# Gating weights through a hyperbolic tangent, and the norms' inverse square root by Newton steps on VectorE

## The chip, the cores and the metric

The kernel runs on one core of one Trainium2 chip. The metric is the device time of one execution in microseconds (us): the median of the runs of a kernel. The kernel before was timed three times: 3077.75, 3078.51 and 3079.79 us. A difference of 0.2% is 6 us.

## The reference

Two blocks follow one another on an input of 8 samples with 32 x 32 positions (1024 tokens) and 64 channels. Block 0 mixes by a Fourier-domain convolution, block 1 by a deformable convolution (a gather of four corners for 8 groups of 9 taps). After each comes the same kind of mixture of experts: every token goes to the two best of eight experts, weighted by a softmax over these two. A layernorm without affine terms stands before each of the four parts. What the change touches:

```python
def _L1_ffn_ref(x, Wg, bg, W1, b1, W2, b2):      # _L0_ffn_ref is the same
    gate_logits = xf @ Wg + bg
    top_w, top_i = jax.lax.top_k(gate_logits, TOP_K)          # TOP_K = 2
    top_w = jax.nn.softmax(top_w, axis=-1)
    w_dense = jnp.sum(jax.nn.one_hot(top_i, E, dtype=xf.dtype) * top_w[..., None], axis=1)
    for e in range(E):
        h = jax.nn.gelu(xf @ W1[e] + b1[e], approximate=False)
        out = out + w_dense[:, e:e + 1] * (h @ W2[e] + b2[e])

def _ln_t(v, eps=1e-05):                          # _ln_c has eps=1e-06
    m = jnp.mean(v, axis=-1, keepdims=True)
    s = jnp.var(v, axis=-1, keepdims=True)
    return (v - m) / jnp.sqrt(s + eps)

x = x + _L0_conv_ref(_ln_c(x), ...)
t = t + _L0_ffn_ref(_ln_t(t), ...)
x = x + _L1_conv_ref(_ln_c(x), ...)
t = t + _L1_ffn_ref(_ln_t(t), ...)
```

## The kernel before, in words

Each engine has a program of its own, written out by hand, and semaphores order the engines against each other. The input X stays on the chip. A first stage of about 460 us does the Fourier convolution for all samples. Then the samples go one after another, in a loop of seven rounds (`Fori(0, B - 1)`) with a part ahead of it and a part behind it.

**One round, in the order in which TensorE, VectorE and ScalarE go through it.** The work on a sample is cut into 8 tiles of 128 tokens for the deformable convolution (`interpolate`, two tiles a call), and into two chunks of 512 tokens for the experts. A round does: `expert_tokens` (the normalized tokens are turned, channels to partitions), `interpolate` of tiles 2 and 3, `experts` of layer 0 for both chunks of the next sample, `interpolate` of tiles 4 and 5, `samples` of the next sample (offsets, weights, indices and the corner table), `interpolate` of tiles 6 and 7, `experts` of layer 1 for chunk 0, `interpolate` of tiles 0 and 1 of the next sample, and `experts` of layer 1 for chunk 1. Ahead of the loop stand `experts` of layer 0 for sample 0 (both chunks), its `samples` and tiles 0 and 1; behind it tiles 2 to 5, chunk 0, tiles 6 and 7, and chunk 1 of the last sample. So `experts` goes over 32 chunks in all.

**`experts`, one chunk.** TensorE multiplies the 8 experts' first weights in 16 pieces r (`hidden`, L545; three PSUM banks), ScalarE takes each through Gelu (L868), TensorE multiplies by the second weights in 4 steps q (`second`, L561), ScalarE adds the bias (Identity, L873), TensorE turns the result back to tokens (`to_tokens`, L570), and VectorE multiplies by the gating weights and adds up (L1199, L1205). `hidden(r)` waits until Gelu r - 3 has freed its bank; `to_tokens(q)` waits for Identity q.

**The gating** (`gates`, L1158) is VectorE's: it scales the logits, ranks the experts by comparisons, subtracts the largest logit (L1177, signal `f_dl`) and marks the first two (`rank`). ScalarE takes the differences through Exp (L864), always ahead of Gelu piece 8 of a chunk, and signals `f_ex`. VectorE then masks (L1180), sums (L1181), takes the reciprocal (L1182) and multiplies (L1183).

**The norm** (`norm`, L1125) is a chain of small and middling VectorE steps over 8 tiles (both halves of a sample) or 4 (one half): mean, difference, squares, their sum, variance plus eps (L1136), reciprocal (L1137). VectorE then waits for ScalarE, which takes the square root (`root`, L835, line L838), and multiplies twice (L1139, L1140). `chain` makes each step wait for the one before it. There are 33 norms. Three stand ahead of the loop (the first expert norm; the sample norm before `samples(0)`; an expert norm before tiles 0 and 1). Four stand in each round: the sample norm between tiles 4 and 5; an expert norm of half 0 between tiles 6 and 7; one of half 1 ahead of `experts` of chunk 0, whose root ScalarE takes ahead of Gelu piece 2 (`early`); and one of both halves behind the gating of chunk 1 (`meanwhile`), whose root ScalarE takes ahead of Gelu piece 14 (`late`). Two stand behind the loop, each straight ahead of the chunk that reads it.

**Tables of ScalarE.** A program that builds the kernel puts an ACT_TABLE_LOAD ahead of a function that is not in the table loaded last; the profile gives it the line of that function.

**GpSimd** does nothing but the gathers: some 24 indirect DMAs per tile into a ring that holds two tiles. It goes on to tile t + 2 when VectorE has staged its indices (`stage`, L1318), which happens behind VectorE's work on tile t. VectorE's products L1360 wait for the gathers' signal (`landed`, L407).

Of the kernel before, what the change touches and what calls it, by code (L numbers as in the profile page):

```python
# [32 lines left out]
I32 = mybir.dt.int32  # L33
ALU = mybir.AluOpType
ACT = mybir.ActivationFunctionType
# [5 lines left out]
T = N // P  # L41
# [27 lines left out]
MAX_SCALE = 6.0  # L69
ROUND = 1.5 * 2.0 ** 23  # L70
TWO_PI_HI, TWO_PI_LO = 6.28125, 2.0 * np.pi - 6.28125
EPS_CHANNEL, EPS_TOKEN = 1e-6, 1e-5
# [4 lines left out]
W_GROUPS = (slice(0, V_COLS), slice(V_COLS, G_COL), slice(G_COL, W_COLS))  # L77
CONV_LINKS, GATE_LINKS, SUM_LINKS, PREP_LINKS, NORM_LINKS, MASK_LINKS = 16, 10, 4, 24, 7, 3

# [25 lines left out]
def build(nc, x, conv, ffns, dcn, const, tables, out):  # L105
    ctx = ExitStack()
    with ctx:
# [3 lines left out]
        def sem(name):  # L111
            return ctx.enter_context(nc.semaphore(name))
# [103 lines left out]
        XN, xc = XX[:, :, 0:C], XX[:, :, C:]  # L216
        stat = two(2, T)
        lg, rank = two(T, E), two(T, E)
# [23 lines left out]
        def bank(n, width=512):  # L242
# [22 lines left out]
        c_link, r_link = sem("c_link"), sem("r_link")  # L265
        f_link, f_var, f_std, f_xn, f_xnT = (sem("f_link"), sem("f_var"), sem("f_std"), sem("f_xn"),
                                             sem("f_xnT"))
        f_logits, f_dl, f_ex, f_hid, f_h, f_y, f_ymul, f_x = (sem("f_logits"), sem("f_dl"), sem("f_ex"), sem("f_hid"),
# [3 lines left out]
        e_max, e_maxT, e_top, e_all, e_link = sem("e_max"), sem("e_maxT"), sem("e_top"), sem("e_all"), sem("e_link")  # L272
        p_link, p_var, p_std, p_xn, p_xnT, p_xt = (sem("p_link"), sem("p_var"), sem("p_std"), sem("p_xn"),
                                                   sem("p_xnT"), sem("p_xt"))
        p_d, p_dcp, p_v, p_vcp, p_sig, p_frac, p_abs, p_hat, p_done = (
# [475 lines left out]
        def _(act):  # L751
# [82 lines left out]

            def root(var, std, count, halves, by):  # L835
                act.wait_ge(var, count + by)
                part = stat[:, 1, tiles_of(halves)]
                nc.scalar.activation(part, part, ACT.Sqrt).then_inc(std, by)  # L838

            def expert_root(m, halves=(0, 1)):  # L840
                root(f_var, f_std, m, halves, len(halves))

            def sample_root(b):
                root(p_var, p_std, b, (0, 1), 1)

            def expert_tokens(c, halves=(0, 1)):
# [4 lines left out]

            def experts(c, layer, chunks, early=None, late=None):
                pairs = 4 * len(chunks)
                done = 2 * c + chunks[0]
                for q in range(pairs + 1):
                    for r in range(4 * q, 4 * q + 4) if q < pairs else ():
                        n = r // 4 % 4 * 4 + r % 2 * 2 + r // 2 % 2
                        if r == 2 and early:
                            early()
                        if r in (8, 24):  # L860
                            chunk = chunks[r // 16]
                            act.wait_ge(f_dl, 2 * c + chunk + 1)
                            part = tiles_of((chunk,))
                            nc.scalar.activation(ex[:, part], lg[:, part], ACT.Exp).then_inc(f_ex, 1)  # L864
# [48 lines left out]

            def interpolate(first, pairs, ends=False, between=None):
                def pair(tile0, last_pair):
                    for s in range(2):
                        tile = tile0 + s
                        if s == 1 and between:
                            between()
# [15 lines left out]
            sample_root(0)  # L935
            samples(0)
            pick_tables(0)
            for p in range(PARTS):
                rows_of(0, p)
            expert_root(2)  # L940
# [15 lines left out]
            expert_root(4 * B, (0,))  # L956
# [3 lines left out]
            expert_root(4 * B + 1, (1,))  # L960
            expert_tokens(2 * B - 1, (1,))
# [4 lines left out]
        def _(dve):  # L966
# [157 lines left out]

            def norm(nth, b, halves, eps, var, std, done, count, by):  # L1125

                link, links = chain(dve, n_link, NORM_LINKS * nth)
                part = tiles_of(halves)
                xb, mean, deviation, centered, xn = at(X, b)[:, part], stat[:, 0, part], stat[:, 1, part], xc[:, part], XN[:, part]
                tile = [P, part.stop - part.start, C]  # L1130
# [12 lines left out]
            def expert_norm(nth, m, b, halves=(0, 1)):  # L1143

                norm(nth, b, halves, EPS_TOKEN, f_var, f_std, f_xn, m, len(halves))

            def sample_norm(nth, b):
                norm(nth, b, (0, 1), EPS_CHANNEL, p_var, p_std, p_xn, b, 1)

# [8 lines left out]
            def gates(u, chunk):  # L1158
# [341 lines left out]
```

## Time and profile before

| | |
|---|---|
| median of three runs | 3078.51 us |
| the profiled execution | 3077.29 us, its span 3075.5 us |
| mean granted clock of TensorE over the span | 0.896 of full speed |
| TensorE matmuls busy | 2348.7 us (76%) |
| VectorE busy | 1975.6 us (64%) |
| GpSimd busy | 1643.5 us (53%) |
| ScalarE busy | 1050.3 us (34%) |
| table loads of ScalarE | 160, 1.283 us each |

The profile comes from one execution. Its lists give, for each instruction, the start in us from the span's start, the duration, and in square brackets the time in which the engine sat idle before it, with the instruction that ended this idle time. Engines are PE (TensorE matmul), PEld (its weight load), DVE (VectorE), ACT (ScalarE), POOL (GpSimd) and SP; a q behind a name is that engine's sequencer. L868 is line 868 of the kernel. In a group, `x63` counts instructions.

### The profile page before, as it was taken

The numbers are of one execution on the slowest core, as the hardware profiler recorded it, in microseconds if no ns is written. First come the engines' busy times: TensorE is split into PE (matmuls) and PEld (weight loads), VectorE is DVE, ScalarE is ACT, GpSimd is POOL, SyncE is SP. The second block draws the span as 40 slices with busy tenths as digits, with TensorE's granted clock in tenths as the row PEclk, the third lists the DMA queues.
The fourth block names the chain that finished last, engine by engine and source line by source line (L and its number), as shares of the span: only waits on it lengthen the run. The fifth ranks groups of instructions, "written<-read, shape, count | busy, mean of one in ns | idle before, by whom it ended". The sixth has DMA issues, their size and how long they took to land.

```text
span 3075.5 us, 69459 instructions
## 1 busy us (share of the span) xinstructions
PE 2348.7 (76%) x21314; PEld 1764.1 (57%) x21314; DVE 1975.6 (64%) x3274; ACT 1050.3 (34%) x1549; POOL 1643.5 (53%) x1539
## 2 busy tenths in 40 slices
PE   3666596477868896888688868886888688868867
PEld 2333242375746675667566756675667566766745
DVE  6999416643675568556855685568556855685635
ACT  1333005214234433443344424442443244424223
POOL 0000002377656766675666666756776667665771
PEclk9878797678989998999899989998999899989979
DMA  4100110212211221122112211221122212221110
GB/s 108 41 27 27 45 55 1 68 46 50 90 38 41 51 89 41 42 51 89 41 43 49 89 44 40 51 80 45 45 50 71 62 43 49 60 69 38 47 47 17
DMA packets 81279, 159.89 MB, mean 52 GB/s; under 512 B 41663, under 2 KB 46189, under 8 KB 78685
## 3 DMA queue, kind: packets, MB, share of 16 engines
q0 software_dynamic: 49056, 99.65, 13.1%
q1 hardware_dynamic: 22592, 50.90, 4.7%
q10 hardware_dynamic: 9134, 3.81, 0.7%
q8 instruction: 178, 2.92, 0.4%
q14 instruction: 319, 2.61, 0.3%
HBM read 122.80 MB, written 31.46 MB: 50 GB/s over the span
## 4 chain that ended last, share of the span: by engine, by line
PE 55%; DVE 17%; issue 14%; ACT 8%; POOL 2%; POOLq 2%; DMA 1%; DVEq 1%; ACTq 0%; SPq 0%
PE psum L667 14%; PE psum L684 13%; PE psum L561 8%; PE psum L545 5%; PE psum L507 4%; PE psum L648 3%; ACT arena L868 2%; POOL arena L422 2%; PE psum L532 2%; ACT L868 2%; PE psum L570 2%; ACT L864 1%; ACT arena L873 1%; PE psum L533 1%; PE psum L526 1%
## 5 line engine op out<-in xcount | busy, mean ns | idle before, releaser
L422 POOL DMA_INDIRECT arena<-corner_table,arena x1519 | 1622.8, 1068 | 895.0 <-issue 582.7
L1360 DVE TENSOR_TENSOR arena<-arena 128x1152 f32<-128x1152 f32 x448 | 582.3, 1354 | 146.1 <-POOLq L407 98.6
L667 PE MATMUL psum<-ident,arena 128*128 128x128 f32 x4608 | 585.2, 282 | 67.2 <-DVE arena L1360 65.6
L684 PE MATMUL psum<-arena 128*128 128x128 f16 x9216 | 549.5, 223 | 62.0 <-issue 53.7
L684 PEld LDWEIGHTS psum<-arena 128*128 128x128 f16 x9216 | 542.0, 99 | 72.0 <-issue 71.3
L667 PEld LDWEIGHTS psum<-ident,arena 128*128 128x128 f32 x4608 | 526.7, 147 | 89.8 <-issue 89.6
L868 ACT ACTIVATE arena<-psum,biasT,w1scale 128x512 f32<-128x512 f32 x512 | 357.5, 779 | 39.7 <-PE psum L545 37.8
L912 ACT ACTIVATE arena<-psum 128x384 f16<-128x384 f32 x192 | 94.1, 490 | 800.8 <-PE psum L637 788.5
L545 PE MATMUL psum<-XT,w_high 128*128 128x512 f16 x512 | 207.9, 406 | 124.3 <-ACT arena L868 103.7
L561 PE MATMUL psum<-arena,w 128*64 128x512 f32 x1024 | 275.0, 662 | 0.0
L395 POOL MEMSET arena<- 128x16128 f32 x1 | 13.5, 13540 | 477.5 <-DVE scaling L1415 477.5
L1199 DVE TENSOR_TENSOR arena<-psum,arena 128x512 f32<-128x512 f32 x128 | 87.8, 691 | 228.1 <-PE psum L570 223.8
L1333 DVE TENSOR_SCALAR arena<-arena,pixel 128x1152 f16<-128x1152 f16 x512 | 225.3, 515 | 3.5 <-ACT arena L912 3.5
L545 PEld LDWEIGHTS psum<-XT,w_high 128*128 128x128 f16 x512 | 51.0, 100 | 277.3 <-ACT arena L868 195.8
L545 PE MATMUL psum<-XT,w_low 128*128 128x512 f16 x512 | 206.9, 404 | 0.0
L926 ACT ACTIVATE arena<-psum 128x512 f32<-128x512 f32 x128 | 76.5, 597 | 349.2 <-PE psum L667 349.2
L497 PE MATMUL psum<-arena 128*128 128x512 f32 x256 | 124.5, 649 | 74.5 <-issue 74.5
L1368 DVE TENSOR_TENSOR arena<-psum,arena 128x384 f32<-128x384 f32 x192 | 101.0, 553 | 81.7 <-PE psum L684 77.2
L561 PEld LDWEIGHTS psum<-arena,w 128*64 128x64 f32 x1024 | 67.8, 149 | 141.3 <-issue 108.2
L618 PE MATMUL psum<-arena,ones_all 128*128 128x504 f32 x16 | 16.1, 1113 | 168.8 <-DVE arena L1300 168.8
L873 ACT ACTIVATE arena<-psum,biasT 128x512 f32<-128x512 f32 x128 | 87.9, 687 | 165.4 <-PE psum L561 165.4
L507 PE MATMUL psum<-arena 128*128 128x512 f32 x256 | 113.2, 606 | 33.1 <-DVE arena L1069 33.1
(224 smaller groups left out, 2931.6 us busy)
## 6 DMA issues: line engine op xcount, KB each, us to landing
corner_table<-arena SPq DMA_DIRECT2D x64, 448.0 KB
arena<-corner_table,arena POOLq DMA_INDIRECT x1519, 3.0
arena<-c_dft SPq DMA_DIRECT2D x16, 1024.0 KB, 4.8
arena<-L_ffn_W ACTq DMA_DIRECT2D x4, 512.0 KB
out_dram<-X SPq DMA_DIRECT2D x8, 256.0 KB, 4.1
w<-L_ffn_W ACTq DMA_DIRECT2D x2, 512.0 KB
arena<-c_taps SPq DMA_DIRECT2D x1, 392.0 KB
wout<-L_conv_out_w ACTq DMA_DIRECT2D x4, 64.0 KB
```

The costliest lines, as they stand in the source:

```text
L422: pool.indirect_dma_start(out=ring[:, slot, k, :], out_offset=None, in_=table_rows_of[parity], in_offset=bass.IndirectOffsetOnAxis(ap=ista ...
L497: mm = nc.tensor.matmul(to, dft[:, s, r, i, :], XL[:, :, i, :], start=(i == 0), stop=(i == T - 1))
L507: mm = nc.tensor.matmul(bank(4 + s), dft[:, s, r, j, :], spectrum[:, j, :], start=(r == 0 and j == 0), stop=(r == 1 and j == T - 1))
L545: mm = nc.tensor.matmul(P_HID[r % HBANKS], w1[part][:, layer, e, half * P:(half + 1) * P], XT16[:, chunk * 512:(chunk + 1) * 512], start=( ...
L561: mm = nc.tensor.matmul(P_YT[q % 2][r % 2 * C:(r % 2 + 1) * C], w2[:, layer, 2 * e + half, :], hid[:, r % HIDS], start=(half == 0), stop=( ...
L667: mm = nc.tensor.matmul(P_TA[g // 4][:, g % 4 * P:(g % 4 + 1) * P], prod[:, slot, k, :], ident[:, :], start=(k == 0), stop=(k == K - 1), i ...
L684: mm = nc.tensor.matmul(P_PICK[p][:, k * P:(k + 1) * P], onehot[:, i, p * PCOLS + k * P:p * PCOLS + (k + 1) * P], tab16[:, part, g, i, :], ...
L868: nc.scalar.activation(hid[:, r % HIDS], P_HID[r % HBANKS], ACT.Gelu, scale=w1scale[:, 3, layer:layer + 1], bias=biasT[:, 2 * E * layer + ...
L873: nc.scalar.activation(ytc[:, (q - 1) % 2], P_YT[(q - 1) % 2], ACT.Identity, bias=biasT[:, at_:at_ + 1]).then_inc(f_yc, 1)
L1333: done = V.tensor_scalar(onehot[:, i, :], rows16.rearrange("p a n -> p (a n)"), pixel[:, i:i + 1], None, ALU.is_equal)
L1360: V.tensor_tensor(prod[:, slot].rearrange("p k (q c) -> p (k q) c", q=4), ring[:, place].rearrange("p k (q c) -> p (k q) c", q=4), weights ...
L1368: V.tensor_tensor(to, P_PICK[p].rearrange("p (n c) -> p n c", c=GC), weights(g * K + p * KP, KP), ALU.mult).then_inc(x_weighted, 1)
```

## The change

In `gates` and `experts`, Exp becomes Tanh of half the difference. The two chosen experts' softmax weights are (1 - t)/2 and (1 + t)/2 with t the tanh of half the (negative) difference of their logits. VectorE masks t by `rank` and sums it as before (the largest logit's own t is 0), then subtracts half the sum from the masked values, and adds 0.5 and masks again. Reciprocal and product become two scalar_tensor_tensor instructions; the count stays.

In `norm`, the reciprocal, the wait for ScalarE and ScalarE's Sqrt go. In their place VectorE makes a first guess of the inverse root from the bits of the variance (one tensor_scalar on the value read as an integer) and takes three Newton steps of three instructions each, every one waiting for the one before it. All calls of `root` on ScalarE go (`expert_root`, `sample_root`, and `early`, `late` and `between` with them), and so do the semaphores f_var, f_std, p_var and p_std. The square roots of the first stage (L773) and of the weights' scaling (L933) stay.

```diff
-CONV_LINKS, ..., NORM_LINKS, MASK_LINKS = 16, 10, 4, 24, 7, 3
+CONV_LINKS, ..., NORM_LINKS, MASK_LINKS = 16, 10, 4, 24, 17, 3
+ROOT_GUESS, ROOT_STEPS = float(0x5F375A86), 3
...
-        stat = two(2, T)
+        stat, inverse = two(2, T), two(2, T)
...
-            def root(var, std, count, halves, by):
-                act.wait_ge(var, count + by)
-                part = stat[:, 1, tiles_of(halves)]
-                nc.scalar.activation(part, part, ACT.Sqrt).then_inc(std, by)
...
-                        if r == 2 and early:
-                            early()
                         if r in (8, 24):
                             chunk = chunks[r // 16]
                             act.wait_ge(f_dl, 2 * c + chunk + 1)
                             part = tiles_of((chunk,))
-                            nc.scalar.activation(ex[:, part], lg[:, part], ACT.Exp).then_inc(f_ex, 1)
-                        if r == 14 and late:
-                            late()
+                            nc.scalar.activation(ex[:, part], lg[:, part], ACT.Tanh, scale=0.5).then_inc(f_ex, 1)
...
-            expert_root(0)
             expert_tokens(0)
...
-                interpolate(b * T + 4, 1, between=lambda: sample_root(b + 1))
+                interpolate(b * T + 4, 1)
                 samples(b + 1)
-                interpolate(b * T + 6, 1, between=lambda: expert_root(4 * b + 4, (0,)))
+                interpolate(b * T + 6, 1)
...
-                experts(2 * b + 2, 1, (0,), early=lambda: expert_root(4 * b + 5, (1,)))
+                experts(2 * b + 2, 1, (0,))
...
-                experts(2 * b + 2, 1, (1,), late=lambda: expert_root(4 * b + 6))
+                experts(2 * b + 2, 1, (1,))
...
                 link(V.tensor_scalar(deviation, deviation, 1.0 / C, eps, ALU.mult, ALU.add))
-                V.reciprocal(deviation, deviation).then_inc(var, by)
-                dve.wait_ge(std, count + by)
-                link(V.tensor_tensor(xn, centered, deviation.unsqueeze(2).broadcast_to(tile), ALU.mult))
-                V.tensor_tensor(centered, centered, deviation.unsqueeze(2).broadcast_to(tile), ALU.mult).then_inc(done, by)
+                link(V.tensor_scalar(root.bitcast(I32), deviation.bitcast(I32), -0.5, ROOT_GUESS, ALU.mult, ALU.add))
+                for _ in range(ROOT_STEPS):
+                    link(V.scalar_tensor_tensor(out=square, in0=root, scalar=-0.5, in1=root, op0=ALU.mult, op1=ALU.mult))
+                    link(V.tensor_tensor(square, square, deviation, ALU.mult))
+                    link(V.scalar_tensor_tensor(out=root, in0=square, scalar=1.5, in1=root, op0=ALU.add, op1=ALU.mult))
+                link(V.tensor_tensor(xn, centered, root.unsqueeze(2).broadcast_to(tile), ALU.mult))
+                V.tensor_tensor(centered, centered, root.unsqueeze(2).broadcast_to(tile), ALU.mult).then_inc(done, by)
...
                 dve.wait_ge(f_ex, u + 1)
                 link(V.tensor_tensor(wtsu, exu, ranku, ALU.mult))
                 link(V.tensor_reduce(out=denu, in_=wtsu, op=ALU.add, axis=AX.X))
-                link(V.reciprocal(denu, denu))
-                link(V.tensor_tensor(wtsu, wtsu, denu.unsqueeze(2).broadcast_to(tiles), ALU.mult))
+                link(V.scalar_tensor_tensor(out=wtsu, in0=denu.unsqueeze(2).broadcast_to(tiles), scalar=-0.5, in1=wtsu,
+                                            op0=ALU.mult, op1=ALU.add))
+                link(V.scalar_tensor_tensor(out=wtsu, in0=wtsu, scalar=0.5, in1=ranku, op0=ALU.add, op1=ALU.mult))
```

## Rows read from the trace of the kernel before

**Rows 1.** The page's chain of work that ended last: shares of the span by engine.

```profile
PE 55%; DVE 17%; issue 14%; ACT 8%; POOL 2%; POOLq 2%; DMA 1%; DVEq 1%; ACTq 0%; SPq 0%
```

**Rows 2.** Groups by line of ScalarE: count, busy us, mean ns, idle us before.

```profile
L868 ACT ACT_TABLE_LOAD x63 | 80.8, 1283 | 1.1
...
L838 ACT ACT_TABLE_LOAD x33 | 42.3, 1283 | 137.2 <-DVE arena L1137 136.7
L864 ACT ACT_TABLE_LOAD x32 | 41.1, 1283 | 0.6
```

**Rows 3.** Timeline of ScalarE around one Exp: start us, duration us, engine, line.

```profile
1364.19 1.28 ACT L864 ACT_TABLE_LOAD   x1
1365.48 0.23 ACT L864 ACTIVATE arena<-arena 128x32 f32<-128x32 f32 x1
1365.73 1.28 ACT L868 ACT_TABLE_LOAD   x1
1367.03 2.78 ACT L868 ACTIVATE arena<-psum,biasT,w1scale 128x512 f32<-128x512 f32 x4
```

**Rows 4.** Timeline of TensorE, three stretches of one round; in brackets the idle before.

```profile
1306.81 0.66 PE L570 MATMUL psum<-ident,arena 128*128 128x128 f32 x4 [2.85 <-ACT arena L873]
...
1310.12 0.66 PE L570 MATMUL psum<-ident,arena 128*128 128x128 f32 x4 [0.79 <-ACT arena L873]
...
1367.86 0.39 PE L545 MATMUL psum<-XT,w_high 128*128 128x512 f16 x1 [2.58 <-ACT arena L868]
...
1393.78 1.94 PE L561 MATMUL psum<-arena,w 128*64 128x512 f32 x8
...
1533.97 0.39 PE L545 MATMUL psum<-XT,w_high 128*128 128x512 f16 x1 [3.00 <-ACT arena L868]
```

**Rows 5.** All waits: who waited for whom, us in total, times, longest us.

```profile
POOL arena L422 <- DVE arena L1318: 290.6, 26, 18.1
...
PE psum L545 <- ACT arena L868: 103.7, 39, 3.0
DVE arena L1360 <- POOLq L407: 98.6, 31, 9.0
...
PE psum L570 <- ACT arena L873: 52.3, 48, 2.8
```

**Rows 6.** Timeline of GpSimd: two gathers that waited for VectorE's staging.

```profile
1336.50 3.91 POOL L422 DMA_INDIRECT arena<-corner_table,arena  x1 [2.48 <-DVE arena L1318]
...
2814.82 3.92 POOL L422 DMA_INDIRECT arena<-corner_table,arena  x1 [13.61 <-DVE arena L1318]
```

**Rows 7.** Timeline of VectorE: first product of three norms, and the wait before it.

```profile
1303.45 0.69 DVE L1139 TENSOR_TENSOR arena<-arena 128x512 f32<-128x512 f32 x1 [3.52 <-ACT arena L838]
...
1422.17 0.69 DVE L1139 TENSOR_TENSOR arena<-arena 128x512 f32<-128x512 f32 x1 [0.27 <-ACT arena L838]
...
1531.86 0.42 DVE L1139 TENSOR_TENSOR arena<-arena 128x256 f32<-128x256 f32 x1 [1.51 <-ACT arena L838]
```

**Rows 8.** Timeline of VectorE: two small linked steps of the gating.

```profile
1366.04 0.19 DVE L1181 TENSOR_REDUCE arena<-arena 128x4 f32<-128x32 f32 x1
1366.26 0.18 DVE L1182 RECIPROCAL arena<-arena 128x4 f32<-128x4 f32 x1
```

**Rows 9.** Line L1136, the variance: duration ns, shortest, median, longest.

```profile
L1136 DVE TENSOR_SCALAR arena<-arena x33: 169/171/368, 461.0 to 3042.1; 128x8 f32<-128x8 f32 x17, 128x4 f32<-128x4 f32 x16
```

**Rows 10.** Timeline of VectorE behind two norms between tiles: its next waits.

```profile
1429.81 5.17 DVE L1360 TENSOR_TENSOR arena<-arena 128x1152 f32<-128x1152 f32 x4 [0.75 <-PE psum L667]
...
1512.74 0.22 DVE L1341 TENSOR_TENSOR X<-X,psum 128x64 f32 x1 [1.45 <-PE psum L648]
```

**Rows 11.** TensorE by stretches: us, busy (instructions), granted clock, DMA share, GB/s.

```profile
1383.00:1387.00 4.00, 1.88 (x12) 1.00 0.36 65
1387.00:1392.00 5.00, 4.53 (x13) 0.66 0.21 52
```

**Rows 12.** Groups by line: the second multiplication, its busy us and mean ns.

```profile
L561 PE MATMUL psum<-arena,w 128*64 128x512 f32 x1024 | 275.0, 662 | 0.0
```

More of the change, by code:

```diff
@@ L77 @@
 W_GROUPS = (slice(0, V_COLS), slice(V_COLS, G_COL), slice(G_COL, W_COLS))
-CONV_LINKS, GATE_LINKS, SUM_LINKS, PREP_LINKS, NORM_LINKS, MASK_LINKS = 16, 10, 4, 24, 7, 3
+CONV_LINKS, GATE_LINKS, SUM_LINKS, PREP_LINKS, NORM_LINKS, MASK_LINKS = 16, 10, 4, 24, 17, 3
 def constants():
@@ L265, in build @@
         c_link, r_link = sem("c_link"), sem("r_link")
-        f_link, f_var, f_std, f_xn, f_xnT = (sem("f_link"), sem("f_var"), sem("f_std"), sem("f_xn"),
-                                             sem("f_xnT"))
+        f_link, f_xn, f_xnT = sem("f_link"), sem("f_xn"), sem("f_xnT")
         f_logits, f_dl, f_ex, f_hid, f_h, f_y, f_ymul, f_x = (sem("f_logits"), sem("f_dl"), sem("f_ex"), sem("f_hid"),
@@ L272, in build @@
         e_max, e_maxT, e_top, e_all, e_link = sem("e_max"), sem("e_maxT"), sem("e_top"), sem("e_all"), sem("e_link")
-        p_link, p_var, p_std, p_xn, p_xnT, p_xt = (sem("p_link"), sem("p_var"), sem("p_std"), sem("p_xn"),
-                                                   sem("p_xnT"), sem("p_xt"))
+        p_link, p_xn, p_xnT, p_xt = sem("p_link"), sem("p_xn"), sem("p_xnT"), sem("p_xt")
         p_d, p_dcp, p_v, p_vcp, p_sig, p_frac, p_abs, p_hat, p_done = (
@@ L833, in _ @@
                           .broadcast_to([3, G])).then_inc(ld_ws, 16)
-            def root(var, std, count, halves, by):
-                act.wait_ge(var, count + by)
-                part = stat[:, 1, tiles_of(halves)]
-                nc.scalar.activation(part, part, ACT.Sqrt).then_inc(std, by)
[L840 to L844, printed above, removed]
             def expert_tokens(c, halves=(0, 1)):
@@ L850, in expert_tokens, with experts @@
                     nc.scalar.activation(XT16[:, cols], P_MISC[half], ACT.Copy, scale=X_SCALE).then_inc(f_x16, 1)
-            def experts(c, layer, chunks, early=None, late=None):
+            def experts(c, layer, chunks):
                 pairs = 4 * len(chunks)
@@ L912, in rows_of, with interpolate @@
                 nc.scalar.activation(rows16[:, p], P_ROWS, ACT.Copy).then_inc(x_rowscp, 1)
-            def interpolate(first, pairs, ends=False, between=None):
+            def interpolate(first, pairs, ends=False):
                 def pair(tile0, last_pair):
@@ L917, in pair @@
                         tile = tile0 + s
-                        if s == 1 and between:
-                            between()
                         for g in range(GP):
@@ L934, in _ @@
             experts(0, 0, (0, 1))
-            sample_root(0)
             samples(0)
@@ L939, in _ @@
                 rows_of(0, p)
-            expert_root(2)
             interpolate(0, 1)
@@ L945, in _ @@
                 experts(2 * b + 1, 0, (0, 1))
-                interpolate(b * T + 4, 1, between=lambda: sample_root(b + 1))
+                interpolate(b * T + 4, 1)
                 samples(b + 1)
-                interpolate(b * T + 6, 1, between=lambda: expert_root(4 * b + 4, (0,)))
+                interpolate(b * T + 6, 1)
                 expert_tokens(2 * b + 2, (0,))
                 pick_tables(b + 1)
-                experts(2 * b + 2, 1, (0,), early=lambda: expert_root(4 * b + 5, (1,)))
+                experts(2 * b + 2, 1, (0,))
                 expert_tokens(2 * b + 2, (1,))
                 interpolate(b * T + 8, 1)
-                experts(2 * b + 2, 1, (1,), late=lambda: expert_root(4 * b + 6))
+                experts(2 * b + 2, 1, (1,))
             interpolate((B - 1) * T + 2, 2)
-            expert_root(4 * B, (0,))
             expert_tokens(2 * B - 1, (0,))
@@ L959, in _ @@
             interpolate((B - 1) * T + 6, 1, True)
-            expert_root(4 * B + 1, (1,))
             expert_tokens(2 * B - 1, (1,))
@@ L1123, in _, with norm @@
             link(reduced)
-            def norm(nth, b, halves, eps, var, std, done, count, by):
+            def norm(nth, b, halves, eps, done, by):
                 link, links = chain(dve, n_link, NORM_LINKS * nth)
@@ L1129, in norm @@
                 xb, mean, deviation, centered, xn = at(X, b)[:, part], stat[:, 0, part], stat[:, 1, part], xc[:, part], XN[:, part]
+                root, square = inverse[:, 0, part], inverse[:, 1, part]
                 tile = [P, part.stop - part.start, C]
@@ L1136, in norm @@
                 link(V.tensor_scalar(deviation, deviation, 1.0 / C, eps, ALU.mult, ALU.add))
-                V.reciprocal(deviation, deviation).then_inc(var, by)
-                dve.wait_ge(std, count + by)
-                link(V.tensor_tensor(xn, centered, deviation.unsqueeze(2).broadcast_to(tile), ALU.mult))
-                V.tensor_tensor(centered, centered, deviation.unsqueeze(2).broadcast_to(tile), ALU.mult).then_inc(done, by)
+                link(V.tensor_scalar(root.bitcast(I32), deviation.bitcast(I32), -0.5, ROOT_GUESS, ALU.mult, ALU.add))
[5 more added lines that the diff above has]
+                V.tensor_tensor(centered, centered, root.unsqueeze(2).broadcast_to(tile), ALU.mult).then_inc(done, by)
                 assert links[0] == NORM_LINKS
             def expert_norm(nth, m, b, halves=(0, 1)):
-                norm(nth, b, halves, EPS_TOKEN, f_var, f_std, f_xn, m, len(halves))
+                norm(nth, b, halves, EPS_TOKEN, f_xn, len(halves))
             def sample_norm(nth, b):
-                norm(nth, b, (0, 1), EPS_CHANNEL, p_var, p_std, p_xn, b, 1)
+                norm(nth, b, (0, 1), EPS_CHANNEL, p_xn, 1)
             def expert_tokens(c, halves=(0, 1)):
```

## The prediction

> **What bounds the kernel now.** I read the chain of work that ended last first [rows 1]: TensorE carries 55% of the span, ScalarE only 8%. So a shorter ScalarE is worth something only where TensorE stands still for it. The groups of ScalarE [rows 2] show what this change can take away there: 32 table loads at Exp, 33 at Sqrt, and 63 at Gelu, of which most bring Gelu's table back behind these two. Then I went to the place of one Exp [rows 3]: from the start of its load to the next Gelu pass 1367.03 - 1364.19 = 2.84 us, two loads and 0.23 us of Exp. TensorE's timeline shows what that costs [rows 4]: hidden piece 11 of the same chunk starts at 1367.86 after 2.58 us of idleness, which a Gelu ended, since its PSUM bank is freed by Gelu piece 8 and that Gelu stood behind the loads. The list of all waits says that this is no single case [rows 5]: TensorE's first multiplication waited 39 times for Gelu, 103.7 us in all. 32 chunks x 2.58 us, and 7 x 3.00 us for the `early` root ahead of Gelu piece 2 (one in each round, [rows 4]), make 103.6 us, so these 39 are the 32 Exps and the 7 early roots, all on TensorE's path. The 48 waits of `to_tokens` for Identity split likewise: 41 x 0.79 + 7 x 2.85 = 52.3 us [rows 4, 5]; the 2.85 is the place of the `late` root, whose loads hold Identity 2 back.
>
> **The change, part by part.**
>
> *Exp to Tanh.* The trace shows no Tanh. Its own time I take as Exp's 0.23 us. What decides is whether Tanh is held by the table that Gelu has loaded. The ends are Identity and Copy, which run between Gelus and cause no load, and Exp, which costs a load before and one behind. I take the first, at some two to one: Gelu's table visibly hosts other functions, and Gelu itself is a product of its argument with a curve of Tanh's shape, level on both sides. That is weak evidence (Sigmoid has such a shape too, and loads its own table), and the other end is a rival with a large chance. With no load Gelu piece 8 starts 2 x 1.28 = 2.57 us earlier, which is what TensorE idles there. There are 32 chunks, but one of them is worth nothing: chunk 1 of layer 1 in the last round lies where GpSimd's gathers set the pace. GpSimd's last wait for a staging ends at 2814.82 [rows 6], ahead of that chunk; from there it gathers without a wait, and VectorE's products wait for it (most of the 31 waits, 98.6 us, [rows 5], are in the first and the last sample). So 31 x 2.57 = -79.7 us.
>
> The Trainium skill, in "ScalarE: Activation LUTs", section "What ACT_TABLE_LOAD costs", puts a switch of tables at about 2.66 us with its drain. By that, two switches would be 5.3 us and 31 pairs -165 us; the rows show 2.84 us for both switches and the Exp together, so the sum goes by the rows.
>
> *Sqrt taken from `early` and `late`.* In each round ScalarE loses two loads and 0.21 us at both places. Early: Gelu piece 2 moves up by about 2.77 us (two loads and the root), less than the 3.00 us that TensorE idles there, so 7 x 2.77 = -19.4 us. Late: Identity 2 comes when it is due, and 2.85 falls to the usual 0.79, -2.06 us, six times, since the seventh lies in the same stretch that GpSimd sets: -12.4 us. The other roots' loads lie between tiles, where ScalarE is idle: nothing.
>
> *Newton steps.* Ten linked steps on 4 or 8 elements. Linked small steps start 1366.26 - 1366.04 = 0.22 us apart [rows 8], so 2.2 us. The nearest such step in the norm itself, L1136, takes 0.171 us at the median and 0.368 at most [rows 9]; the bounds for ten are 1.7 and 3.7 us, and I stay at 2.2, as the pitch holds the wait too. What goes: the reciprocal with its link, 0.2, and the wait for ScalarE, 0.27 us where the load was hidden, 1.51 at the early root, 3.52 at the late one [rows 7]. So a norm becomes 2.2 - 0.47 = 1.73 us longer, the early one 0.5 us longer, the late one 1.5 us shorter. On the path:
> - Four norms stand alone, with all engines behind them (two ahead of the loop, two behind it): 4 x 1.73 = +6.9 us.
> - Between tiles (two in each round and one ahead of the loop) the cover is VectorE's lead in `interpolate`: behind the sample norm its next wait for TensorE is still 0.75 us, behind the half norm 1.45 us [rows 10]. What is left of 1.73 us, 1.0 and 0.3 us, falls on products that TensorE reads one after another about a microsecond later. I cost it at 0; without that cover it is 15 x 1.73 = 26 us.
> - Early: the 0.5 us delay the gating and with it `f_dl`, for which Tanh waits. Gelu needs the time until piece 8 anyway; 0, at most 7 x 0.5.
> - The gating's last two instructions stay two, of the same size: 0.
>
> *TensorE's clock.* After the stall at the second Exp the granted clock was 0.66 in the stretch 1387 to 1392, after 1.00 before it [rows 11]; that is a fall to the lower of the two levels, 1.2 GHz, for part of the stretch, behind 2.6 us without matmuls. The second multiplication pays: 8 of them take 1.94 us at the high level [rows 4], 128 such groups would be 248 us, and they took 275.0 [rows 12]. 27 us is the upper bound of what comes back if all falls go. Some lie behind pauses that stay (the first multiplications of a chunk after `samples`). I take 15, ends 0 and 27.
>
> *GpSimd's lead.* From staging tile 2 to staging tile 4 GpSimd gathers two tiles, and was 2.48 us early at the second staging [rows 6]. That stretch holds chunk 1 of layer 1 and becomes 2.57 + 2.06 + about 1 of clock = 5.7 us shorter, so GpSimd comes up to 3.2 us late. At most 7 x 3.2 = 22 us are lost if all of it reaches VectorE; the ring holds two tiles, so most of it should not: +4, ends 0 and 22.
>
> Sum: -79.7 - 19.4 - 12.4 + 6.9 - 15 + 4 = -115.6 us. The profiled execution took 3077.29 us, 1.2 under the median of the three runs; 3077.3 - 115.6 + 1.2 = 2963 us. By the ends: -79.7 - 19.4 - 12.4 + 6.9 - 27 = -132 us gives 2947; with no clock and GpSimd's 22 us, -83 us, it is 2996.
>
> **The rivals.**
>
> *Tanh brings its own load.* Then the pair of loads at Gelu piece 8 stays, in all 32 chunks, and with it most of the clock falls. Left are -19.4 - 12.4 + 6.9 and some 5 us of clock, -30 us: 3049 us. For it: every change between Gelu and another curve, Exp or Sqrt, costs a load [rows 2]. Against it: nothing but what I said above. The Trainium skill, in "ScalarE: Activation LUTs", section "Table sets: the hidden batching unit", lists tanh with exp and with sigmoid and gives gelu a set apart; by that listing the time would be this rival's. No row here shows which holds.
>
> *GpSimd takes over.* The gathers need the same time as before, and each round has less of it. GpSimd waited 290.6 us for staging in 26 waits [rows 5], some 36 us for each of the 8 samples, and a round loses some 17 us. So it should not bind on the whole; only the stretch above can, and if every late staging passed through, the time would be 2963 + 18 = 2981 us. Within the range.
>
> *Slower: VectorE becomes the bound.* One mechanism: Newton steps that nothing covers. With Tanh reloading, the gains are -32 us. Against these stand the four lone norms (+6.9), 15 between tiles (+26) and the early ones (+3.5): +36 us. At the pitch of 0.22 us and with no cover at all it is thus about even, 3083 us; each 0.1 us more in a step costs 1 us in 26 norms. At the longest L1136, 0.37 us [rows 9], that is 36 + 39 - 32 = +43 us, 3121 us. It decides from a step of 0.22 us upwards, and only without cover and without Tanh in Gelu's table. Against it: 0.171 us is the median, and the cover is in the rows [rows 10].
>
> **How the numbers follow.** Tanh without a load, at 2963: 0.62, its own range 2947 to 2996. Of it, GpSimd passing its lateness through: some 0.08. Tanh with a load, at 3049: 0.30. No change by compensation: 0.03. Slower: 0.05. As the first case alone holds less than 8 in 10, the range reaches to the second, whose bounds are 3041 (10 us of clock) and 3056 (no clock, and a little of the norms): 2945 to 3055. This kernel's measurement can tell about 0.2%, 6 us, from no change. Both main cases are faster than that: faster 0.92, same 0.03, slower 0.05.
>
> **What the changed kernel's profile would show.** No table load at L838. At Tanh's line no load, and at Gelu one or two per round, if the first case holds; 32 and some 50 if the second does. TensorE's 39 waits for Gelu fall from 103.7 us to a few, or to about 83 us in the second case. The waits of `to_tokens` fall by some 14 us. Ten steps ahead of L1139 start 0.22 us apart. The second multiplication's busy time falls from 275.0 toward 260 us. VectorE's waits for GpSimd's signal stay near 98.6 us; if they grow by ten or more inside the rounds, GpSimd has taken over. The forecast is wrong if Tanh loads, if steps of 4 elements cost much over 0.22 us, or if an instruction that was late behind Gelu is late again for another reason (the gating's `f_dl`, for one).

## The result, and the profile after

The changed kernel takes 2937.11 us (median of four runs, 2934.24 to 2947.59); the kernel before, on the same chip, 3078.26 (3077.75 to 3079.79). The ratio is 0.9547, with a 95% interval of 0.9522 to 0.9571: 141 us faster. The forecast's sum was 115.6 us faster, and the time lies 8 us below the range. The profiled execution took 2935.0 us, 142.3 less than that of before.

The answers to [rows 2], the groups of ScalarE by line (count | busy us, mean ns | idle us before them):

```profile
L852 ACT ACT_TABLE_LOAD x15 | 19.2, 1283 | 0.3
...
L838 ACT ACT_TABLE_LOAD x7 | 9.0, 1283 | 12.3 <-issue 12.3
...
L850 ACT ACTIVATE arena<-arena 128x32 f32<-128x32 f32 x32 | 7.1, 221 | 1.9 <-DVE arena L1158 1.9
```

Tanh (L850) has no load of its own; Gelu (now L852) loads 15 times where it loaded 63 times. L838 is now the Copy of `expert_tokens`: at the top of each round another table is loaded there, while ScalarE is idle, which is why Gelu needs one load more per round than one would count. ScalarE's timeline round one Tanh, in place of [rows 3] (start us, duration us, engine, line, in brackets the idle before):

```profile
1326.64 2.78 ACT L852 ACTIVATE arena<-psum,biasT,w1scale 128x512 f32<-128x512 f32 x4
1330.49 0.69 ACT L857 ACTIVATE arena<-psum,biasT 128x512 f32<-128x512 f32 x1 [1.07 <-PE psum L560]
1331.08 2.78 ACT L852 ACTIVATE arena<-psum,biasT,w1scale 128x512 f32<-128x512 f32 x4
1334.63 0.69 ACT L857 ACTIVATE arena<-psum,biasT 128x512 f32<-128x512 f32 x1 [0.78 <-PE psum L560]
1335.21 0.22 ACT L850 ACTIVATE arena<-arena 128x32 f32<-128x32 f32 x1
1335.33 2.77 ACT L852 ACTIVATE arena<-psum,biasT,w1scale 128x512 f32<-128x512 f32 x4
```

The Gelu behind Tanh starts 0.12 us after Tanh's start; now it is ScalarE that waits for TensorE (0.78 for the second multiplication). The list of all waits, against [rows 5] (us in total, times, longest us):

```profile
POOL arena L421 <- DVE arena L1300: 130.6, 17, 16.8
DVE arena L1342 <- POOLq L406: 108.8, 35, 8.9
...
PE psum L569 <- ACT arena L857: 32.3, 41, 0.8
...
PE psum L569 <- DVE arena L1181: 10.8, 7, 1.7
...
PE psum L544 <- ACT arena L852: 1.1, 5, 0.2
```

TensorE's waits for Gelu are gone, 103.7 to 1.1 us. `to_tokens` (L569) waits 43.1 us in place of 52.3, and seven of these waits have a new releaser: VectorE, at the line that multiplies the experts' outputs by their weights. TensorE's timeline shows it at the place of the `late` root (compare the 2.85 of [rows 4]):

```profile
1251.51 0.39 PE L544 MATMUL psum<-XT,w_high 128*128 128x512 f16 x1
...
1257.92 1.94 PE L560 MATMUL psum<-arena,w 128*64 128x512 f32 x8
1261.39 0.63 PE L569 MATMUL psum<-ident,arena 128*128 128x128 f32 x4 [1.54 <-DVE arena L1181]
1261.95 1.94 PE L560 MATMUL psum<-arena,w 128*64 128x512 f32 x8
1264.67 0.55 PE L569 MATMUL psum<-ident,arena 128*128 128x128 f32 x3 [0.79 <-ACT arena L857]
```

VectorE's timeline over the same stretch says why, and gives the Newton steps' pitch:

```profile
1256.94 0.17 DVE L1115 TENSOR_SCALAR arena<-arena 128x8 int32<-128x8 int32 x1
1257.15 0.17 DVE L1117 SCALAR_TENSOR_TENSOR arena<-arena 128x8 f32<-128x8 f32 x1
1257.35 0.17 DVE L1118 TENSOR_TENSOR arena<-arena 128x8 f32<-128x8 f32 x1
...
1259.12 0.73 DVE L1120 TENSOR_TENSOR arena<-arena 128x512 f32<-128x512 f32 x1
1259.95 0.69 DVE L1121 TENSOR_TENSOR arena<-arena 128x512 f32<-128x512 f32 x1
1260.56 1.28 DVE L1181 TENSOR_TENSOR arena<-psum,arena 128x512 f32<-128x512 f32 x2
```

The ten steps take 1259.12 - 1256.94 = 2.18 us, and they stand, with the rest of the norm, ahead of the products that free the banks of `to_tokens`.

The groups of TensorE's two expert multiplications (busy us, mean ns), first of the kernel before (the second one is in [rows 12]), then of the kernel after:

```profile
L545 PE MATMUL psum<-XT,w_high 128*128 128x512 f16 x512 | 207.9, 406 | 124.3 <-ACT arena L868 103.7 <-issue 7.6 <-DVE arena L1325 5.5
L545 PE MATMUL psum<-XT,w_low 128*128 128x512 f16 x512 | 206.9, 404 | 0.0
```

```profile
L560 PE MATMUL psum<-arena,w 128*64 128x512 f32 x1024 | 248.0, 605 | 0.0
L544 PE MATMUL psum<-XT,w_high 128*128 128x512 f16 x512 | 203.4, 397 | 22.5 <-issue 7.7 <-DVE arena L1307 5.5 <-DVE XT L1136 4.3
L544 PE MATMUL psum<-XT,w_low 128*128 128x512 f16 x512 | 201.2, 393 | 0.0
```

This is the main finding. The second multiplication takes 248.0 us, which is 128 groups at 1.94 us, the group's time at the high level: all 27.0 us came back. The two groups of the first add up to 404.6 in place of 414.8; since its high and low pieces overlap in time, what the engine is shorter busy with it is less, 289.3 to 280.9, 8.4 us. The page of the changed kernel has the whole of TensorE:

```profile
PE 2308.8 (79%) x21314; PEld 1757.2 (60%) x21314; DVE 2023.3 (69%) x3571; ACT 891.6 (30%) x1404; POOL 1685.6 (57%) x1539
```

The same 21314 multiplications were busy 2348.7 us before. So of the 142.3 us between the two profiled executions, 39.9 are shorter busy time of TensorE, and 102.4 are less idle time. In the stretch behind the second Tanh, which answers to [rows 11], the granted clock (the column behind the five engines) stays at 1.00, 2.4 GHz:

```profile
1331.00:1336.00 5.00, 5.00 (x26) 2.17 (x25) 1.31 (x6) 4.22 (x9) 3.78 (x5) 1.00 0.20 54
1336.00:1348.00 12.00, 10.43 (x60) 4.43 (x59) 6.70 (x14) 6.84 (x11) 9.18 (x10) 1.00 0.24 54
```

Finally the chain of work that ended last, which answers to [rows 1]: ScalarE's 8% have become 3%, and VectorE's share has grown.

```profile
PE 56%; DVE 20%; issue 14%; ACT 3%; POOL 3%; POOLq 2%; DMA 1%; DVEq 1%; ACTq 0%; SPq 0%
```

### The profile page after: what moved, and what is told of

It is laid out like the page before. It is cut to its first block, busy times and chain, and to the rows that moved or that the text cites. A ratio compares the mean times of both kernels' runs of the same rounds, so it can differ in the third digit from the quotient of the medians.

```text
span 2933.2 us, 69824 instructions
## 1 busy us (share of the span) xinstructions
PE 2308.8 (79%) x21314; PEld 1757.2 (60%) x21314; DVE 2023.3 (69%) x3571; ACT 891.6 (30%) x1404; POOL 1685.6 (57%) x1539
## 4 chain that ended last, share of the span: by engine, by line
PE 56%; DVE 20%; issue 14%; ACT 3%; POOL 3%; POOLq 2%; DMA 1%; DVEq 1%; ACTq 0%; SPq 0%
PE psum L666 15%; PE psum L683 14%; PE psum L560 7%; PE psum L544 5%; PE psum L506 4%; PE psum L647 4%; POOL arena L421 3%; PE psum L531 2%; PE psum L569 2%; PE psum L532 1%; PE psum L525 1%; ACT arena L857 1%; POOLq L433 1%; ACT arena L852 1%; PE psum L636 1%
## 5 line engine op out<-in xcount | busy, mean ns | idle before, releaser
L421 POOL DMA_INDIRECT arena<-corner_table,arena x1519 | 1664.8, 1096 | 719.0 <-issue 569.9
L1342 DVE TENSOR_TENSOR arena<-arena 128x1152 f32<-128x1152 f32 x448 | 582.5, 1354 | 150.6 <-POOLq L406 108.8
L852 ACT ACTIVATE arena<-psum,biasT,w1scale 128x512 f32<-128x512 f32 x512 | 355.3, 781 | 41.5 <-PE psum L544 40.1
L560 PE MATMUL psum<-arena,w 128*64 128x512 f32 x1024 | 248.0, 605 | 0.0
L496 PEld LDWEIGHTS psum<-arena 128*128 128x128 f32 x256 | 55.0, 219 | 140.5 <-issue 140.5
L560 PEld LDWEIGHTS psum<-arena,w 128*64 128x64 f32 x1024 | 62.1, 136 | 121.1 <-issue 90.2
```

Source lines behind the costliest of these rows:

```text
L421: pool.indirect_dma_start(out=ring[:, slot, k, :], out_offset=None, in_=table_rows_of[parity], in_offset=bass.IndirectOffsetOnAxis(ap=ista ...
L496: mm = nc.tensor.matmul(to, dft[:, s, r, i, :], XL[:, :, i, :], start=(i == 0), stop=(i == T - 1))
L560: mm = nc.tensor.matmul(P_YT[q % 2][r % 2 * C:(r % 2 + 1) * C], w2[:, layer, 2 * e + half, :], hid[:, r % HIDS], start=(half == 0), stop=( ...
L1342: V.tensor_tensor(prod[:, slot].rearrange("p k (q c) -> p (k q) c", q=4), ring[:, place].rearrange("p k (q c) -> p (k q) c", q=4), weights ...
```

## Experiments

Each kernel ran four times, beside seven runs of the kernel before on the same chip. The medians of these seven are 3077.27 us for the two halves, `loads_back` and `keep_busy`, 3077.30 for the pauses and the Newton steps, and 3079.05 for the rest. Differences to the changed kernel are from its 2937.11 us.

**Each half alone.** `tanh_alone` is the kernel before with the two gating edits:

```diff
-nc.scalar.activation(ex[:, part], lg[:, part], ACT.Exp).then_inc(f_ex, 1)
+nc.scalar.activation(ex[:, part], lg[:, part], ACT.Tanh, scale=0.5).then_inc(f_ex, 1)
...
-link(V.reciprocal(denu, denu))
-link(V.tensor_tensor(wtsu, wtsu, denu..., ALU.mult))
+link(V.scalar_tensor_tensor(out=wtsu, in0=denu..., scalar=-0.5, in1=wtsu, op0=ALU.mult, op1=ALU.add))
+link(V.scalar_tensor_tensor(out=wtsu, in0=wtsu, scalar=0.5, in1=ranku, op0=ALU.add, op1=ALU.mult))
```

> The kernel before with Tanh in the gating alone; the norms keep reciprocal and Sqrt. Theory (stalls of TensorE behind ScalarE's loads, and the clock falls behind these stalls, make the whole gain): TensorE's waits for Gelu fall from 103.7 us to about 7 x 3.0 = 21 us, the waits of to_tokens stay near 52 us, and the time is that of the changed kernel plus 7 x 2.77 + 6 x 2.06 us for the two roots, less 5 us for the lone norms, plus 5 to 12 us of clock: 2962 to 2972 us. Rival (the Newton steps gain beyond the loads that they save, by freeing ScalarE between tiles): over 2985 us.

Measured: 2970.75 us, ratio 0.9654 (0.9638 to 0.9670), 106.5 us faster, as the theory said. Its waits:

```profile
PE psum L570 <- ACT arena L873: 52.3, 48, 2.8
...
PE psum L545 <- ACT arena L868: 21.0, 7, 3.0
```

32 waits went, 103.7 - 21.0 = 82.7 us, 2.58 each; the seven of 3.00 us at the early roots stayed, and so did the waits of `to_tokens`. TensorE's busy time fell from 2348.7 to 2327.9 us, 20.8 us, which with the waits makes nearly the whole gain.

`newton_alone` is the changed kernel with Exp put back, the same edit turned round.

> The changed kernel with Exp, reciprocal and product in the gating again; Newton steps in the norms. This is what the rival 'Tanh brings its own load' would have been, forecast at 3049 us. Theory (stalls and clock): 32 waits for Gelu of 2.58 us again, 83 us, the second multiplication's busy time back to some 265 to 270 us, time 3038 to 3050 us. Rival (the clock falls were the early and late roots' doing): the busy time stays under 255 us and the time is near 3018 us.

Measured: 3041.28 us, ratio 0.9886 (0.9870 to 0.9903), 36.0 us faster. Its waits:

```profile
PE psum L544 <- ACT arena L852: 82.7, 32, 2.6
...
PE psum L569 <- ACT arena L857: 37.9, 48, 0.8
```

Here the 32 waits at Exp stay and the seven early ones are gone. `to_tokens` waits 48 x 0.79 us, with none for VectorE: as long as Exp's loads hold TensorE up, the norm at the late place is in time. The two gains add up to 142.5 us, and both parts together gave 141.2, so in sum the halves add up to within the intervals. They are not independent in each part: the waits of `to_tokens` are 43.1 us with both halves and 37.9 with this one.

**The load alone.** `loads_back` leaves Tanh in and adds an Exp into a spare tile, which nobody reads, ahead of the same Gelu:

```diff
+if r % 16 == 8:
+    nc.scalar.activation(spare[:, :], consts[:, 0:1].broadcast_to([P, 32]), ACT.Exp)
```

> The changed kernel, with one idle Exp on 32 elements ahead of Gelu piece 8 of each chunk, whose result nobody reads: the weights still come by Tanh, only the two loads return. Theory (the loads are all of it): as newton_alone, 3038 to 3052 us. Rival (the gating's arithmetic or its waits have a share): under 3025 us.

Measured: 3057.45 us, ratio 0.9939 (0.9922 to 0.9955). It is 120 us above the changed kernel, 5 us above the upper end of what was expected and 16 us above `newton_alone`. TensorE's waits for Gelu are back (87.2 us in 32, 4.5 more than there), and the second multiplication takes 265.6 us; the rest of the 16 us wasn't traced. The gating's arithmetic is here that of the changed kernel, so the gain of `tanh_alone` is not the arithmetic's but that of the loads' time on ScalarE.

**Is it ScalarE's pause, or the load?** `pause_long` and `pause_short` put linked Copies of 504 columns at the same place, which need no load: four (some 2.5 us) or two (some 1.2 us).

```diff
+if r % 16 == 8:
+    for part in range(4):     # pause_short: 2, and 2 * in the wait
+        nc.scalar.activation(spare[:, :], consts[:, 0:1].broadcast_to([P, 504]), ACT.Copy).then_inc(s_pause, 1)
+        act.wait_ge(s_pause, 4 * (2 * c + chunks[r // 16]) + part + 1)
```

> The changed kernel with a pause of ScalarE ahead of Gelu piece 8 of each chunk: four linked Copies of 504 elements, some 2.5 us, that nobody reads. No table is loaded for them. Theory (a load costs what any pause of its length costs at this place): TensorE waits 32 times some 2.4 us, the second multiplication's busy time rises from 248 us to 262 to 268 us, 3030 to 3055 us, as with the two loads back. Rival (the load itself disturbs more than its time, by draining ScalarE or the clock): under 3020 us.

> The same with two Copies, some 1.25 us. Theory (stall and clock both follow the length of the pause): TensorE waits 32 times some 1.1 us, 36 us, the busy time of the second multiplication rises by at most half of what the long pause adds, 2965 to 2985 us. Rival (any pause costs the clock): busy time as with the long pause, 2985 us and more.

Measured: 3039.49 us (ratio 0.9881, 0.9864 to 0.9897) and 2965.94 us (0.9646, 0.9630 to 0.9662). Of `pause_long` the second multiplication's group, and one stretch behind a stall of 2.43 us (columns as in [rows 11]):

```profile
L561 PE MATMUL psum<-arena,w 128*64 128x512 f32 x1024 | 268.3, 648 | 0.0
```

```profile
1372.00:1375.80 3.80, 1.44 (x9) 0.77 (x7) 2.40 (x7) 3.60 (x8) 2.88 (x4) 1.00 0.28 50
1375.80:1380.00 4.20, 4.13 (x11) 0.96 (x12) 1.29 (x3) 2.02 (x4) 3.23 (x4) 0.59 0.23 57
```

Of `pause_short` the same group, and a stretch behind a stall of 1.12 us:

```profile
L561 PE MATMUL psum<-arena,w 128*64 128x512 f32 x1024 | 248.0, 605 | 0.0
```

```profile
1344.00:1348.00 4.00, 2.96 (x16) 1.15 (x12) 1.34 (x5) 3.08 (x7) 3.09 (x4) 1.00 0.24 63
1348.00:1352.20 4.20, 4.11 (x20) 1.65 (x21) 2.34 (x5) 3.63 (x7) 3.29 (x4) 1.00 0.27 43
```

A pause of ScalarE of that length does it without a load too. But the two pauses aren't in proportion. TensorE waited 80.0 us for Gelu in the long one, and the time rose by 102.4 us over the changed kernel's; TensorE's busy time rose by 30.6 us (2339.4 against 2308.8), 20.3 of it in the second multiplication. In the short one it waited 38.5 us, and the time rose by 28.8 us, less than the waits, with no more busy time (2305.7). Of the 9.7 us between, 5.2 are found at `to_tokens`: with either pause its waits are back at 48 x 0.79, as the norm at the late place is then in time.

```profile
PE psum L570 <- ACT arena L862: 37.9, 48, 0.8
```

The granted clock fell within 6 us of the stall's end at 16 of the 32 long stalls and at none of the 32 short ones; in the kernel before, at 20 of the 39 stalls at Gelu. So the price of a stall here has two parts, the stall itself and the lower level behind it (1.2 GHz for part of the stretch, 0.59 granted), and the second came with the stalls of 2.43 us and not with those of 1.12 us.

**The clock alone.** `keep_busy` is the kernel before with every load and every wait left in, and 13 multiplications that nobody reads in each of the 32 pauses:

```diff
+if q % 4 == 2 and q < pairs:
+    pe.wait_ge(f_dl, 2 * c + chunk + 1)
+    for _ in range(13):
+        nc.tensor.matmul(P_MISC[0][:, P:4 * P], w1[0][:, layer, 0, 0:P], XT16[:, P:4 * P], start=True, stop=True)
```

> The kernel before, with 13 matmuls of 384 columns (some 2.1 us) into an unused part of a bank in the 2.58 us that TensorE waits ahead of hidden piece 11; nobody reads them. No stall is shortened. Theory (the granted clock falls because TensorE stands still there): the second multiplication's busy time falls from 275 us to 250 to 260 us and the time by 12 to 25 us, to 3053 to 3066 us. Rival (the clock falls for another reason, or costs nothing): busy time and time as before, 3078 us, or some us more.

Measured: 3055.93 us, ratio 0.9926 (0.9910 to 0.9943), 21 us faster than before, with 416 multiplications added and nothing taken out. The second multiplication's group:

```profile
L561 PE MATMUL psum<-arena,w 128*64 128x512 f32 x1024 | 257.7, 626 | 0.0
```

275.0 to 257.7 is 17.3 us. No hidden piece could start earlier, so what came back is clock: the falls came from TensorE's standing still. `tanh_alone`, which takes the same 32 pauses away and leaves the same others, ends near it, at 261.6. One thing stays open: the stretch of tiles 2 and 3 of each round, in which no instruction was added, took about 41 us in place of 38, some 18 us in all; the profiled execution, 14.7 us shorter than that of before, would have been some 33 shorter without it.

**How many Newton steps have cover.** `ROOT_STEPS` is 3 in the change; each further step adds three instructions.

```diff
-ROOT_GUESS, ROOT_STEPS = float(0x5F375A86), 3
+ROOT_GUESS, ROOT_STEPS = float(0x5F375A86), 6     # steps12: 12
```

> The changed kernel with six Newton steps in place of three: 9 small instructions more in each norm, 2.0 us at 0.22 us each. Theory (only the four lone norms and the late norm are bare; between tiles and early they are covered): 4 x 2.0 + 6 x 2.0 us, 20 us, 2950 to 2965 us. Rival 1 (all covered but the lone ones): 2940 to 2948 us. Rival 2 (the cover of 0.75 and 1.45 us between tiles was already used up by three): 26 norms x 2.0 us, 52 us, 2980 to 2995 us.

> Twelve Newton steps: 27 small instructions more, 5.9 us in each norm. Theory: no cover left anywhere but a microsecond or two, 31 norms x 4 to 5.9 us, 3050 to 3110 us, about as slow as the kernel before. Rival (the norms between tiles still find cover in TensorE's waits): under 3020 us.

Measured: 2979.67 us (ratio 0.9679, 0.9662 to 0.9695) and 3116.69 us (1.0129, 1.0112 to 1.0146). Both are above the theory's range, by 15 and by 7 us, and the first lies just under the second rival's range. Of `steps6` and then of `steps12` the waits of TensorE that grew:

```profile
PE psum L569 <- DVE arena L1181: 22.5, 7, 3.3
...
PE psum L544 <- ACT arena L852: 9.9, 7, 1.9
```

```profile
PE psum L569 <- DVE arena L1181: 50.3, 7, 7.4
...
PE psum L544 <- ACT arena L852: 39.2, 7, 5.8
```

The late and the early place have hardly any cover left at three steps: from 3 to 12 these two rows grow by 39.5 and 38.1 us, and the clock falls again (L560 258.7, then 271.7 us). Between tiles the cover forecast holds at three: the stretch of tiles 4 and 5 takes 37.9 us a round before, 38.05 with 3 steps, 39.7 with 6 and 43.5 with 12. But there it is nearly used up, as the second rival of `steps6` had it: of the 2.0 us that three more steps add, 1.65 show. The stretch with `samples` and the half norm grows by only 0.3 us a round at six, so that norm still had cover.

**GpSimd.** `few_gathers_before` and `few_gathers_after` leave the conditional gathers out of either kernel, so that GpSimd can't set the pace.

```diff
-with pool.If(((word >> first) & (2 ** (last - first) - 1)) != 0):
-    ...
+pass
```

> The kernel before without the conditional gathers (5 of 7 groups of each tile and the taps 4 to 8 of the other two): GpSimd issues 8 gathers for each tile, so it should set the pace nowhere. The output lacks these corners. The first and the last sample get shorter by what VectorE waited for GpSimd: some 60 and 15 us, about 3000 us. It is the base for the run with the change.

> The changed kernel without the conditional gathers. Theory (in the first and the last sample GpSimd takes back some 9 us of the gain: 7 us behind the last chunk of layer 1, 2 us in sample 0): the difference to the same kernel without the change grows from 141 us to some 148 to 152 us. Rival (GpSimd takes nothing back, the gains there are lost to something else): 139 to 143 us.

Measured: 2989.84 and 2835.83 us (ratios 0.9707 and 0.9209, the latter 0.9194 to 0.9224). The change is worth 154.0 us without them, and 141.2 with them. Of the 13 us, 7.1 are found in one place: tiles 2 to 5 of the last sample take 106.0 us before and 113.1 after with all gathers, 79.4 and 79.4 without. GpSimd takes back there what the last chunks had gained. The other part goes with the second multiplication, whose clock was lower in the base without the gathers (L561's counterpart takes 282.0 us there, 275.0 with them); why it was lower isn't settled. Inside the rounds GpSimd takes nothing: VectorE's waits for it are all in the first and last stretches of either kernel, none between 1100 and 2650 us.

**A version beyond it.** The one load left in `samples` is Sigmoid's. `tanh_offsets` makes it a Tanh too, with the half and the offset moved into the weights and one instruction of VectorE; `tanh_offsets_2steps` also takes one Newton step away.

```diff
-nc.scalar.activation(sg, D[:, :, OFF_SC:OFF_WT], ACT.Sigmoid).then_inc(p_sig, 1)
+nc.scalar.activation(sg, D[:, :, OFF_SC:OFF_WT], ACT.Tanh, scale=0.5).then_inc(p_sig, 1)
...
-link(V.scalar_tensor_tensor(out=pos, in0=xy, scalar=MAX_SCALE, in1=sg..., op0=ALU.mult, op1=ALU.mult))
+link(V.scalar_tensor_tensor(out=pos, in0=sg..., scalar=1.0, in1=xy, op0=ALU.add, op1=ALU.mult))
```

> The changed kernel with the Sigmoid of the offsets' scale in `samples` as Tanh too: sg = tanh(x/2), pos = (sg + 1) times the offsets, which the weights and biases already carry times 3, half of the largest scale. So Gelu's table stays from the first chunk on. Theory: the load at Sigmoid (1.28 us, ahead of a chain of VectorE steps that TensorE waits for) goes 8 times, and the load at the first Gelu behind `samples` goes too, of which some 0.4 us or more was waited for: 10 to 18 us, 2917 to 2927 us. Rival (the loads there are covered): 2933 to 2939 us.

> The same with two Newton steps: three small instructions less in each norm, 0.66 us. Theory (bare at the four lone norms and the late one): another 4 x 0.66 + 6 x 0.66 us, 6 to 7 us under the run with three. Rival: no difference beyond 2 us.

Measured: 2932.26 us (2920.73 to 2933.49; ratio 0.9512, 0.9491 to 0.9534) and 2919.70 us (0.9474, 0.9458 to 0.9490), the lowest with the whole output. With the first, 19 table loads are left of 48, but only 5 us of the expected 10 to 18 came, which is within the 6 us that can be told from no change. `tanh_offsets`' list of waits:

```profile
POOL arena L421 <- DVE arena L1305: 126.0, 17, 15.1
DVE arena L1347 <- POOLq L406: 125.8, 41, 9.0
```

The stretch of `samples` with tiles 6 and 7 became 9.5 us shorter, and VectorE waited 17.0 us longer for GpSimd (125.8 against 108.8); 10.7 of these lie inside one round, between 2155 and 2173 us, where the changed kernel had no such wait. So in that round GpSimd set the pace. With one step less, the wait of `to_tokens` for VectorE falls from 10.8 us in 7 to 1.9 in 2. That run is 12.6 us faster than the one before it, twice the 6 to 7 expected; what gave the rest isn't known.

## Why the prediction was wrong

The mechanism was in the main the forecast one, and the time fell below the range. The step that failed is **TensorE's clock**: "27 us is the upper bound of what comes back if all falls go. Some lie behind pauses that stay (the first multiplications of a chunk after `samples`). I take 15, ends 0 and 27." Both halves of it missed. No fall was left in the second multiplication (248.0 us), so the value was its upper end. And the bound itself was read from one line: the first multiplication runs in the same stretches and gave back 8.4 us more, and TensorE's busy time as a whole fell by 39.9 us. 39.9 came in place of 15, 24.9 of the 26.7 us by which the sum was short; the other terms together were forecast at 100.6 us, and TensorE's idle time fell by 102.4. That they fit so well is in part luck, as their misses, told below, went both ways. `keep_busy` shows that this gain is there without any stall being shortened, and `pause_short` and `pause_long` that it isn't in proportion to the stall.

The other terms, by the profile:
- *Exp to Tanh and the early roots*: -79.7 and -19.4 forecast, 102.6 us of waits gone (103.7 to 1.1). Right, and 3.5 us too small in sum; each load pair cost the 2.58 us that the rows said (32 in `tanh_alone`). What the forecast left out for the last round GpSimd took back, as told above.
- *The late root*: -12.4 forecast. The seven waits of 2.85 us became 10.8 / 7 = 1.54, not 0.79, and `to_tokens` gained 9.2 us. I had put ScalarE next behind its own loads, and had not asked whether VectorE would be there. With Exp's loads gone too, TensorE comes sooner, and VectorE, behind ten linked steps, is late. `newton_alone`, with 48 x 0.79, shows that it needs both halves.
- *Newton steps*: 2.2 us for ten, measured 2.18. Between tiles covered, as forecast: 37.9 to 38.05 us a round. The early norm cost 0.23 us of a stall at most, 1.1 us in all. The four lone norms cost +4.0 in place of +6.9: three of them +1.5 or +1.6 each, while the first became 0.7 us shorter, as Sqrt's load there had stood bare on the path.
- *GpSimd's lead*: +4 forecast in the rounds, 0 found; 7.1 us found in the last sample, where I had left a pair of loads and a late root, 4.6 us, out of the gain for it.
- With the clock these differences come to 24.9 + 2.9 + 3.5 - 3.2 - 3.1 = 25.0 us of the 26.7. The other 1.7 us were not traced to instructions.

Of the rivals, *Tanh brings its own load* fell: no load at L850 in 32 Tanhs. The Trainium skill, in "ScalarE: Activation LUTs", section "Table sets: the hidden batching unit", lists tanh beside exp and sigmoid and gives gelu a set apart; the trace disagrees, for here 32 Tanhs between Gelus caused none. The same page's section "What ACT_TABLE_LOAD costs" has some 2.66 us for one switch; the 32 waits that went were 2.58 us for two switches, so the rows decided rightly. *GpSimd takes over* held in the last sample only. *VectorE becomes the bound* didn't happen at three steps, but its mechanism is real: at twelve the kernel is 1.3% slower than before. It decides earlier at two places than I had looked at, the late and the early one.

## What to carry to other kernels

Where one engine's short pause stops TensorE, price the pause and, apart from it, the lower clock behind it: compare the busy time of every multiplication in the stretch, not of one line, with its time at the high level; that difference is the upper bound of the second price, and when all such pauses go, take the bound. When a wait goes, ask each engine that feeds the waiting instruction whether it would have been in time; here the second one stood 0.75 us behind the first. And try whether a function can be written in another whose table is already loaded before moving loads about.

## What the runs showed of the hardware

- Tanh, between Gelus, needs no table load (32 of 32), and Copy and Identity need none either, but at the top of each loop round a Copy has one, which Gelu then has to undo (7 loads at L838).
- Behind 32 stalls of TensorE of 1.20 us on average (38.5 us) its clock never fell, and the kernel lost less than their sum, 28.8 us; behind 32 of 2.5 us (80.0) it fell 16 times, and they cost 102.4 us.
- Multiplications without use, put into a pause of the kernel before, made it 21 us faster.
- Linked instructions of VectorE on 4 or 8 elements per partition start some 0.2 us apart (1257.15 to 1257.35); ten of them take 1.97 to 2.38 us in the 33 norms of the changed kernel.
